# Cross attention and self attention of the second layer as one stage over one list of steps

**Profiler page.** How to read it: one execution, slowest core, us unless ns; L and a number is a source line. 1 busy time by engine, 2 the same in 40 slices (tenths; PEclk the granted TensorE clock), 3 DMA queues, 4 the chain that set the end, 5 groups by cost and what they waited for, 6 DMA issues and landing times. The chain is left out here.

```text
span 421.9 us, 7693 instructions; the slowest of 8 cores (415.9 to 421.9 us)
## 1 busy us (share of the span) xinstructions
PE 331.2 (79%) x2827; PEld 262.1 (62%) x2827; DVE 256.1 (61%) x535; ACT 198.8 (47%) x460; POOL 159.7 (38%) x99
## 2 busy tenths in 40 slices
PE   0989883993999999999960779860658767699996
PEld 0445662762988888898940456650246536599996
DVE  4387566359554536363338889737467654888863
ACT  2366741313656566565501357732367324546531
POOL 2000323000874756565208554425342221464700
PEclk9999998555899999999995599965698655999999
DMA  5899002910389999996007523000404031054000
GB/s 153 250 312 298 12 2 87 314 55 1 101 219 314 284 350 306 314 321 203 2 0 228 179 56 97 2 0 0 149 7 146 0 89 61 2 150 151 2 2 22
DMA packets 37036, 55.25 MB, mean 131 GB/s; under 512 B 2666, under 2 KB 27656, under 8 KB 36872
## 3 DMA queue, kind: packets, MB, share of 16 engines
q1 hardware_dynamic: 36472, 54.53, 41.9%
q10 hardware_dynamic: 528, 0.24, 0.2%
HBM read 53.38 MB, written 0.23 MB: 127 GB/s over the span
## 5 line engine op out<-in xcount | busy, mean ns | idle before, releaser
L772 POOL TENSOR_TENSOR w_first<-w_staged,w_first 128x1024 f16<-128x1024 f32 x32 | 68.9, 2175 | 65.8 <-ACT w_first L763 65.8
L1658 POOL TENSOR_TENSOR m_split<-m_staged,m_split 128x1024 f16<-128x1024 f32 x24 | 51.1, 2133 | 53.9 <-ACT m_split L1651 53.9
L1267 PE MATMUL ex_yb<-w_second,ex_h 128*128 128x256 f32 x256 | 59.2, 384 | 0.2 <-DVE ex_yf L1158 0.2
L1267 PEld LDWEIGHTS ex_yb<-w_second,ex_h 128*128 128x128 f32 x256 | 47.4, 190 | 6.2 <-issue 0.5
L1255 PE MATMUL ex_hid<-ex_xT,w_first 128*128 128x128 f16 x768 | 47.3, 223 | 0.9 <-ACT ex_xT L1199 0.8
L1255 PEld LDWEIGHTS ex_hid<-ex_xT,w_first 128*128 128x128 f16 x768 | 44.7, 100 | 3.6 <-issue 3.2
L1212 ACT ACTIVATE ex_h<-ex_hid,b 128x128 f32<-128x128 f32 x128 | 36.5, 368 | 17.6 <-PE ex_hid L1255 17.6
L1163 DVE SCALAR_TENSOR_TENSOR ex_y<-ex_yf,ex_slot_gate,ex_y 128x256 f16<-128x256 f32 x16 | 32.3, 2018 | 9.3 <-ACT ex_y L1226 9.3
L1158 DVE TENSOR_TENSOR ex_yf<-ex_yb,b 128x256 f32<-128x256 f32 x16 | 6.8, 424 | 50.6 <-PE ex_yb L1267 50.6
L2188 PE MATMUL ex_z<-hT,m_split 128*128 128x224 f16 x192 | 25.4, 272 | 3.8 <-DVE ex_p L2114 3.8
L1651 ACT ACTIVATE m_split<-m_staged 128x1024 f16<-128x1024 f32 x24 | 24.8, 1047 | 6.0 <-PEq L106 3.6
(11 more groups left out here) (362 smaller groups left out, 704.2 us busy)
## 6 DMA issues: line engine op xcount, KB each, us to landing
w_staged<-in_w SPq DMA_DIRECT2D x16, 1024.0 KB, 13.4
w_second<-in_w SPq DMA_DIRECT2D x16, 1024.0 KB, 11.0
m_staged<-in_m_w SPq DMA_DIRECT2D x24, 512.0 KB, 6.3
b<-in_b SPq DMA_DIRECT2D x1, 2048.0 KB, 11.7
xa_wl<-in_w0l SPq DMA_DIRECT2D x1, 768.0 KB, 14.2
k<-khi SPq DMA_DIRECT2D x16, 46.9 KB, 7.2
ctx<-in_ctx SPq DMA_DIRECT2D x2, 281.2 KB
rows<-in_rows SPq DMA_DIRECT2D x1, 544.5 KB, 14.4
```

What stands on the lines that cost most here:

```text
L772: eng.tensor_tensor(core.w_first[:, e % RING, 1, at], core.w_staged[:, e % STAGES, at], core.w_first[:, e % RING, 0, at], ALU.subtract).th ...
L1267: last = pe.matmul(yb[0:SLOTS, 0:D], h[:, e % 2, f, :], core.w_second[:, e % RING, f * D:(f + 1) * D], start=(f == 0), stop=(f == FC - 1))
L1658: eng.tensor_tensor(core.m_split[e][:, 1, n, :], core.m_staged[:, e % M_STAGED, n, :], core.m_split[e][:, 0, n, :], ALU.subtract).then_inc ...
```

**Timings so far.**

| | before |
|---|---|
| time, median of 3 runs | 423.74 us (422.99 to 423.96) |
| time of the profiled execution, and its span | 423.64 us, 421.9 us |
| PE busy | 331.2 us (79%) |
| DVE busy | 256.1 us (61%) |
| ACT busy | 198.8 us (47%) |
| POOL busy | 159.7 us (38%) |
| DMA, mean over the span | 131 GB/s |
| mean granted TensorE clock of the 8 cores | 0.858 to 0.877 |

**Task.**

```python
# per core: B = 2 sequences, S = 112 tokens, D = 256; 16 heads of 16; context of 375 x 192
# cross attention (gated, no mask)
q = layernorm(x) @ Wq + bq                     # [2, 112, 256]
k, v = ctx @ Wk + bk, ctx @ Wv + bv            # [2, 375, 256]
p = softmax(q k^T / 4)                         # 16 heads, 112 x 375
x = x + tanh(g_xattn[1]) * ((p v) @ Wo + bo)
# feed-forward part: a small transformer block
n = layernorm(x)
r = rmsnorm(n); q, k, v = rope(r @ wq), rope(r @ wk), r @ wv
h = n + (softmax(causal(q k^T / 4)) v) @ wo
m = rmsnorm(h); probs = softmax(m @ router)    # 8 experts, top 2
out = h + sum_e combine_e * (silu(m @ w1_e) * (m @ w3_e)) @ w2_e
x = x + tanh(g_ffn[1]) * out
```

**Modification.** The two stages become one, `l1_attention_stage`, with one list of steps ATTENTION ("c" steps are cross attention's, "s" steps self attention's). Self attention's opening steps of batch 0 stand among the last groups of cross attention, batch 1's among batch 0's groups of self attention. All steps share eight PSUM banks (two for scores, two for maxima, one for outputs, three for the rest). The layer norm statistics are taken for each batch by itself. The padded arrays q1 and q2 are cleared, and the causal and identity arrays made, by GpSimd at the end of the first layer's experts stage; the key and value arrays of self attention are cleared by ScalarE. The staging buffer of the second experts' weights now shares memory with that of the first experts' (`w_staged`), and its first two loads are issued in the first experts' stage.

```diff
-M_LOADS = {"xa1": (0, 3), "sa": (3, 6), "ex1": (6, E1)}
-M_PIECES = {"xa1": range(0, 3), "sa": range(3, 3 * 4), "ex1": range(3 * 4, 3 * E1)}
+M_LOADS = {"ex0": (0, M_STAGED), "at": (M_STAGED, 6), "ex1": (6, E1)}
+M_PIECES = {"at": range(0, 3 * 4), "ex1": range(3 * 4, 3 * E1)}
...
             @block.gpsimd
             def _(pool):
                 for j in range(EARLY.stop, E0 * PIECES):
                     split_low(core, pool, j)
+
+                for q in (core.q1, core.q2):
+                    pool.memset(q[:], 0.0)
+                pool.wait_ge(causal_in, 16)
+                pool.tensor_scalar(core.causal_heads[:].rearrange("p (i s) -> p i s", i=HG), widen(causal[:], 1, HG), 0.0,
+                                   -MASK_ROOT, ALU.is_lt, ALU.mult)
+                pool.tensor_scalar(core.ident_scaled[:].rearrange("p (i s) -> p i s", i=HG), widen(core.identh[0:S, 0:S], 1, HG),
+                                   MASK_ROOT, 0.0, ALU.mult, ALU.add)
...
+def attention_order():
+    fill = {(0, 0): [("cq", 1, 0)], (2, 3): [("cnorm", 0, 0)], (4, 3): [("cnorm", 0, 1)],
+            (5, 0): [("chT", 0, 0), ("chT", 0, 1)], (5, 1): [("cwo", 0, 0), ("cwo", 0, 1), ("turns", 0, 0)],
+            (5, 2): [("sln1", 0, 0)], (6, 0): [("sln2", 0, 0)], (6, 2): [("sx", 0, 0)], (6, 3): [("cnorm", 1, 0), ("sqk", 0, 0)],
+            (7, 0): [("sturn", 0, 0)], (7, 2): [("shalf", 0, 0)],
+            (7, 3): [("chT", 1, 0), ("sq1T", 0, 0), ("skT", 0, 0), ("sv", 0, 0)],
+            (8, 0): [("smax", 0, 0), ("sq1T", 0, 1), ("skT", 0, 1)],
+            (8, 2): [("sq2T", 0, 0), ("smax", 0, 1), ("sq1T", 0, 2)], (8, 3): [("cnorm", 1, 1)]}
...
+    fill = {0: [("chT", 1, 1), ("cwo", 1, 0), ("cwo", 1, 1), ("sln1", 1, 0)], 1: [("sln2", 1, 0)],
+            2: [("sx", 1, 0), ("sout", 0, 0)], 3: [("sqk", 1, 0)]}
+    for c in range(H1 // HG):
+        order += first(c - 1, "slow") + first(c, "sst") + first(c + 2, "smax") + first(c + 1, "sq2T") + first(c, "shigh")
+        order += first(c - 1, "spv") + first(c + 3, "sq1T") + fill.get(c, [])
+    order += [("slow", 0, 3), ("sturn", 1, 0), ("spv", 0, 3), ("shalf", 1, 0), ("sout", 0, 1), ("sq1T", 1, 0), ("skT", 1, 0),
+              ("shT", 0, 0), ("smax", 1, 0), ("sv", 1, 0), ("sq1T", 1, 1), ("skT", 1, 1), ("shT", 0, 1), ("smax", 1, 1),
+              ("sq2T", 1, 0), ("sq1T", 1, 2)]
...
+BANK_COUNT = {"score": 2, "top": 2, "out": 1, "mix": 3}
...
+M_HIGHS_AFTER = {("cx", 1, 0): 4, ("chigh", 0, 5): 1, ("chigh", 0, 11): 1, ("chigh", 1, 5): 1, ("shigh", 0, 0): 1,
+                 ("shigh", 0, 1): 1, ("shigh", 0, 2): 1, ("shigh", 1, 0): 1, ("shigh", 1, 1): 1}
+M_LOWS_AFTER = {("cq1T", 0, 0): 4, ("clow", 0, 4): 1, ("clow", 0, 10): 1, ("clow", 1, 4): 1, ("sx", 1, 0): 2, ("shn", 0, 0): 3}
+CLOW_BY = {(g, t): "dve" if t == CT - 1 and g < 6 else "pool" for g in range(B * H1 // HG) for t in range(CT)}
...
-                for b in range(B):
-                    pool.memset(q2[:, b, :, :], 0.0).then_inc(zeroed_q2, 1)
-
-                k2_places = core.s_kk[:, :, 1, :].rearrange("p b (h d) -> p b h d", d=PAD)
-                pool.memset(core.s_kk[:], 0.0).then_inc(sa_zeroed, 1)
-                pool.memset(core.s_v[:], 0.0).then_inc(sa_zeroed, 1)
...
-                        if b == B - 1:
-                            for b1 in range(B):
-                                dve.memset(q1[:, b1, :, :], 0.0).then_inc(zeroed_q1, 1)
```

More of the change, by code:

```diff
@@ L789, with place_diagonals, keep @@
 MASK_ROOT = 32768.0
+def place_diagonals(core):
+    def keep(name, shape, dt=F32):
+        return core.xa1_stack.enter_context(core.nc.sbuf_tensor(name, shape, dt, side="right"))
+    core.q1, core.q2 = (keep(n, [S, B, H1 // HG, HG * DIAGONAL], F16) for n in ("q1", "q2"))
+    core.causal_heads, core.ident_scaled = (keep(n, [S, HG * S], F16) for n in ("causal_heads", "ident_scaled"))
 class ContextPrep:
@@ L1132, in _ @@
                         core.prep.place_keys(sp, e - RING)
+                sp.dma_start(causal[:], core.inp["causal"]).then_inc(causal_in, 16)
+                for e in range(*M_LOADS["ex0"]):
+                    wait_split(core, sp, E0 - STAGES + e + 1)
+                    load_mixture(core, sp, e, e + 1)
                 sp.wait_ge(core.k_moved, 16 * HG * 2 * 3)
@@ L1306, in _ @@
                         scatter(i - 2)
[L1309 to L1330, removed]
@@ L1685 @@
-SA_ORDER = sa_order()
-SA_HIGHS_AFTER = {("norm", 0, 0): 3, ("x", 1, 0): 1, ("v", 0, 0): 1, ("v", 1, 0): 1, ("st", 0, 3): 1, ("st", 1, 1): 1,
-                  ("st", 1, 3): 1}
-SA_LOWS_BEFORE_POWER = 7
-SA_BANKS = {"x": "score", "kT": "score", "st": "score", "qk": "top", "max": "top", "v": "out", "pv": "out",
-            "q1T": "mix", "q2T": "mix", "hT": "mix", "wo": "mix", "hn": "mix", "router": "mix"}
-def sa_banks(what, b):
-    return {("qk", 1): "out", ("v", 1): "score"}.get((what, b), SA_BANKS.get(what))
@@ new lines, with bank_event @@
+ATTENTION = attention_order()
+ATTENTION_BANKS = {"cst": "score", "sx": "score", "skT": "score", "sst": "score", "cmax": "top", "sqk": "top", "smax": "top",
+                   "cpv": "out", "spv": "out"}
+ATTENTION_BANKS.update({what: "mix" for what in ("cx", "cq", "cq1T", "cq2T", "chT", "cwo", "sq1T", "sq2T", "sv", "shT", "swo",
+                                                 "shn", "srouter")})
+BANK_COUNT = {"score": 2, "top": 2, "out": 1, "mix": 3}
+def bank_event(what, b, j):
+    if what in ("cwo", "swo"):
+        return what, b, 0
+    if what == "cpv":
+        return what, b, j - j % (H1 // 2)
+    if what == "spv":
+        return what, b, j - j % 2
+    return what, b, j
@@ L1730, in l1_self_attn_stage @@
         headsT = st.sb("headsT", [128, B, DC, S])
[L1731 to L1739 removed]
+        add = st.sb("add", [S, B, D])
@@ new lines, in l1_attention_stage @@
+        t1, t2 = (core.w_staged[0:S, STAGES - 1, n * B * 2 * D:(n + 1) * B * 2 * D].rearrange("p (b n) -> p b n", b=B)
+                  for n in range(2))
+        qk = st.sb("qk", [S, B, 2, H1, HD1])
+        kT = st.sb("kT", [128, B, 2, NC, S], F16)
+        spT = st.sb("spT", [S, 2, W])
+        sph, spl = (st.sb(n, [S, 2, W], F16) for n in ("sph", "spl"))
+        hTf = st.sb("hTf", [128, B, DC, S])
+        banks = {n: [st.bank(f"{n}{m}") for m in range(count)] for n, count in BANK_COUNT.items()}
@@ L1745, in l1_self_attn_stage @@
+            "khi_ready sk2_ready sq2_ready sk1_ready v_written v_hi v_lo kT_written kT_ready sq1T_written sq1T_ready "
+            "smax_written sm_ready sq2T_written sq2T_ready sst_written sprobs_ready sph_ready spl_ready spv_written "
+            "out_step out_read sheads_ready shT_written sheadsT_ready swo_written h_ready hss_ready hrr_ready hn_ready "
             "hn_written hTf_ready hi_ready router_written router_read".split())
-        taking = {n: [e for e in SA_ORDER if sa_banks(*e[:2]) == n and sa_first(*e) == e] for n in banks}
@@ L1748, in at, with own_block @@
         def at(what, b, j=0):
-            return nth(SA_ORDER, what, b, j)
+            return nth(ATTENTION, what, b, j)
         def bank_of(what, b, j=0):
-            n = sa_banks(what, b)
-            return banks[n][taking[n].index(sa_first(what, b, j)) % 2]
+            n = ATTENTION_BANKS[what]
+            return banks[n][BANK_ORDER[n].index(bank_event(what, b, j)) % BANK_COUNT[n]]
         def diagonal(q, b):
             return q[:, b, :, :].rearrange("p c w -> p (c w)").rearrange("p (h w) -> p h w", w=DIAGONAL)[:, :, 0:PAD]
+        def own_block(q, b, c, i):
+            return q[:, b, c, i * 128:(i + 1) * 128]
@@ L1759, in k_places, with by_head, pair, lows_made @@
         def k_places(b, z):
             return kk[:, b, z, :].rearrange("p (h d) -> p h d", d=PAD)
-        pair = lambda a: a[:].rearrange("p (k two) -> p k two", two=2)
+        def by_head(a):
+            return a.rearrange("p (h d) -> p h d", d=HD1)
+        def pair(a):
+            return a[:].rearrange("p (k two) -> p k two", two=2)
+        pl_ready = {"dve": pl_dve, "pool": pl_pool}
+        def lows_made(g, t):
+            by = CLOW_BY[g, t]
+            return pl_ready[by], [k for k in sorted(CLOW_BY) if CLOW_BY[k] == by].index((g, t)) + 1
@@ L1764, in l1_self_attn_stage, with low, low_by @@
+        def low(eng, b, j):
+            c, t = divmod(j, CT)
+            g = NC * b + c
+            eng.wait_ge(ph_ready, CT * g + t + 1)
+            after(eng, pv_written, HG * (g - 1))
+            eng.tensor_tensor(pl[:, g % 2, t, :], pT[:, t, :], ph[:, g % 2, t, :], ALU.subtract)\
+               .then_inc(lows_made(g, t)[0], 1)
+        def low_by(b, j):
+            return CLOW_BY[NC * b + j // CT, j % CT]
         with nc.Block() as block:
@@ L1767, in _ @@
             def _(sp):
-                load_mixture(core, sp, *M_LOADS["sa"])
+                sp.dma_start(freqs[:], inp["freqs"][0:S, :]).then_inc(freqs_in, 16)
+                for dst, src in ((s_wqk, "s_wqk"), (s_wv, "s_wv"), (s_wo, "s_wo"), (router, "router")):
```

(147 more changed lines are left out.)

718 lines of the change are left out of this document (262 added, 456 removed).

**Estimate beforehand.** The prediction took the changed stretch to be bound by chains, not one engine's work: 424 less 9 (opening), less 20 (seam), plus 5 (coarser interleaving, bank waits, weight splits) gives 400 us, with 387 to 412 us 8 times in 10.

**Outcome.** Change in run time: -2.4%.

The kernel after takes 413.10 us, median of 4 runs (412.88 to 413.50), against 423.37 us before (median of 4, 422.77 to 423.96): a ratio of 0.9759, 95% interval 0.9741 to 0.9776, so 10.3 us less. The profiled execution took 413.06 us with spans of 408.3 to 411.2 us and a mean granted clock of 0.871 to 0.876.

What follows compares the result with a forecast made beforehand.

Steps and rivals of the forecast that it cites:

- the opening: Start of second attention, from 223 us: building diagonals and masks beforehand should shrink it by about 7 + 2 = 9 us.
- GpSimd had room for this work at the end of the stage before: GpSimd's 20.82 us idle gap before second attention: about 7 us of clears and masks fits in it.
- the seam: Between cross and self attention, 268 to 305 us: 37 us holding about 16 us of VectorE work; some 20 us could go.
- the 7 us stall: In the seam: two base normalisations on VectorE take 7.36 us beside GpSimd's 7.04 us of work; counted as out.
- The 5 us taken off for coarser interleaving: Deduction from the savings: 5 us for coarser interleaving, waits on shared banks and GpSimd's weight splits slowing VectorE again.
- the interleaving itself would fill the seam: One list runs batch 0's self attention opening among batch 1's cross attention groups; part of the seam's 20 us.
- a late step in one list stalls what stands behind it: Each engine's one list for two attentions: a late self attention step stalls cross attention groups; 4 us of new waits.
- The forecast's case for a slower kernel: Merged attention: late-step stalls plus 7 us stall copies three or four times, 28 + 4 us against 29 saved: 427 us; slower 0.06.

**Why the prediction was wrong.**

The prediction said 400 us (387 to 412) for a kernel that took 413.1 us. The direction was right, the size less than half: 10.3 us off where 24 were forecast.

The main cause of the measured outcome: the change took 6.4 us out of the opening and only 3.9 us out of everything else, because VectorE still stood still beside runs of GpSimd's weight pieces (2.1 us each, the low float16 halves of the second experts' weights) on the path of batch 1, 5.13 us in one split of 0.62 us and 6.33 us in one normalisation of 0.35 us. With five such pieces in another place, and two of ScalarE's halves earlier, the kernel took 399.8 us instead of 413.1, and the attention stage 107.0 to 107.5 us on all eight cores instead of 119.4 to 119.9.

- That moving the clears and masks ahead would shorten the opening: right. The two normalisations fell from 7.62 to 0.73 us. Its size was forecast at 9 us, the sum of the stall and VectorE's own clears. With the arrays put back in the opening the kernel took 419.5 us, so it is 6.4 us. The query projection had been done by TensorE while VectorE cleared; now VectorE waits 2.90 us for it.
- That GpSimd had room for this work at the end of the stage before: right. It forecast about 7 us of work; the clears and masks took 11 us, from 204.33 to 215.30 us, and GpSimd still idles 7.67 us before the attention stage begins.
- That the seam would give some 20 us, "once the 7 us stall is out": this step failed. The 7.36 us of base normalisations did go, to about 0.4 us each, but the weight pieces that had stood beside them were still to be done, and the new list put them beside others: two pieces in a row behind batch 1's statistics, three in a row beside batch 0's last normalisation. The kernel before had one piece alone beside that normalisation, which then took 2.20 us, not 6.33. The 5 us taken off for coarser interleaving, bank waits and such stalls together was the mis-sized term: moving the five pieces gave 13.3 us. The seam's 20 less 13.3 are 6.7 us, and 3.9 were measured for all but the early arrays.
- That the interleaving itself would fill the seam: it did, and gave little, so this step failed too. Of the 20 us of the seam 7 were the stall, which leaves 13 for the interleaving. (The VectorE work from 268 to 305 us of the kernel before was also misread: about 16 us without the stall in the forecast, 19.80 - 6.6 = 13.2 us in the trace.) With all of cross attention first and then all of self attention, in the same stage with the same early arrays, the kernel took 414.0 us, 0.9 us more (2.1 us by the stage on eight cores). With the weight pieces moved in both it was 404.2 against 399.8 us, 4.4 us (5.4 by the stage). Counted from the stage's first VectorE step, batch 0's rotation starts at 52.9 us in the interleaved list and at 67.2 us in the other; but batch 1's cross attention is added at 65.8 us against 56.7, and its rotation starts at 81.6 us against 71.1. The stage ends at 119.6 against 122.1 us. What batch 0 wins by 14 us, batch 1 loses by 10, and batch 1 ends the stage. In the last 38 us, with only the end of batch 0 beside it, TensorE is busy 56% of the time at a granted clock of 0.63. I had priced the hole in the seam by VectorE's work, but the work doesn't bound the stage: 79.16 us of VectorE's in 119.6.
- That a late step in one list stalls what stands behind it: right as a mechanism. TensorE waits 4.8 us for batch 0's normalised input with batch 1's group behind it in the list. It can't be had by moving that step alone: with batch 0's opening later in the list the kernel took 417.2 us.
- The forecast's case for a slower kernel was "copies of the 7 us stall" that return three or four times and reach 427 us. The mechanism returned, twice, 4.5 and 6.0 us above the steps' own lengths, and 413 us came of it.
- That the kernel without these stalls takes 399.8 us, the forecast's 400, is luck: the opening gave 6.4 us where 9 were forecast and the interleaving 4 to 5 where 13 were. Part of what made up for it is that the kernel before had more stalls than the one counted, steps of 0.35, 0.62 and 0.62 us that took 2.20, 2.18 and 1.75 us beside single pieces.

The Trainium skill's page "SBUF — State Buffer", section "Who interferes with whom", states that VectorE's copies, casts and tensor-scalar steps in two-port modes contend with GpSimd for a shared port pair, which whoever issues first holds for the whole instruction, that its tensor-tensor steps with both inputs in SBUF contend with a GpSimd instruction that reads SBUF, and that tensor reductions on trn2 never contend. The traces here agree on which steps stood: a tensor-scalar (6.33 us), a tensor-tensor (5.13 us) and a cast (9.10 us) did, and a reduction beside a 6.29 us run of pieces kept its 0.63 us. The same pieces in another place took 13.3 us less, so the stall is a thing of placement and not of amount.

**What to carry to other kernels.**

A stall that two engines make by running side by side isn't removed with the step in which it was seen: before a gain counts on it, look where the new order puts GpSimd's long pieces, and place them beside VectorE steps that read PSUM or beside its waits. In an interleaving of two halves, price the half that ends last, not the hole that is filled: what fills it stands ahead of the late half in every engine's list. Where a clear or copy is moved away, look for the transfer or matmul that was hidden under it.

**What the runs showed of the hardware.**

VectorE can stand through several GpSimd instructions that follow each other without a gap. In the kernel after, a split of 0.62 us stood 5.13 us beside a short step and two pieces of 2.1 us, and a normalisation of 0.35 us stood 6.33 us beside three. With the arrays cleared in the opening, a cast of 0.43 us stood 9.10 us beside a mask step and four pieces. Each ended within 0.5 us of the run's end. The same page of the Trainium skill speaks of a block for an instruction; here it lasted for the run of them.

It isn't always so. In the second experts' stage of the kernel after, two pieces follow each other without a gap, and VectorE gets in between (VectorE's line, then GpSimd's):

```profile
357.78 1.81 DVE L2069 TENSOR_TENSOR ex_split<-ex_p,ex_split 128x224 f16<-128x224 f32 x1
```
```profile
357.22 4.36 POOL L1363 TENSOR_TENSOR m_split<-w_staged,m_split 128x1024 f16<-128x1024 f32 x2 [2.90 <-ACT m_split L1356]
```

This split of 0.37 us is done at 359.59 us, 0.25 us after the first piece's end, and the second piece takes 2.27 us instead of 2.13. With the arrays cleared in the opening, both happened in one execution with the same instructions: on four cores the cast stood 8.0 to 9.1 us, until the last piece was done, and on the other four it stood 1.3 us and the step behind it 2.2 us, each done 0.3 us after the end of a piece, with other pieces still to come.

How long the piece has run when the VectorE step begins doesn't settle it alone: the split above got in from 0.56 us after the piece's start, a cast on one core of the other kernel waited for all four pieces from 0.62 us after the start of the first. No run varied this, so what decides it is open. Several pieces in a row can thus cost more than the same pieces with gaps, and how much can differ from core to core.
